# A macaron layer's attention loop: TensorE does the level of 16 ahead of the output projection, and the PSUM banks are handed out in that sequence

**Profile.** One profiled execution on the slowest core, in us unless ns is written; L12 is line 12 of the kernel. 1 busy time (PEld: TensorE's weight loads), 2 busy tenths in 40 slices (PEclk: granted clock), 3 DMA queues, 4 the chain that ended last, 5 costly groups with the idle time before them and its releaser, 6 DMA issues. The chain is left out here.

```text
span 1118.9 us, 23474 instructions
## 1 busy us (share of the span) xinstructions
PE 935.3 (84%) x7416; PEld 764.8 (68%) x7417; DVE 753.5 (67%) x1787; ACT 418.5 (37%) x783; POOL 546.3 (49%) x723
## 2 busy tenths in 40 slices
PE   3432999999993599999999999988642999999995
PEld 2331999999993256676757676767531899999995
DVE  4762677777673457979797988966432577777674
ACT  3631443344340255262635445341201344334442
POOL 3783344444443614557574848554233244444443
PEclk9999999999997699999999999998765899999998
DMA  8936321222210010002011020104412122222220
GB/s 283 323 132 261 125 58 55 57 56 61 68 50 24 19 39 20 2 2 78 30 47 46 30 76 0 59 1 149 173 58 99 47 60 55 57 57 59 61 66 12
DMA packets 42654, 82.64 MB, mean 74 GB/s; under 512 B 7838, under 2 KB 23390, under 8 KB 41696
## 3 DMA queue, kind: packets, MB, share of 16 engines
q1 hardware_dynamic: 33392, 50.90, 15.5%
q0 software_dynamic: 9200, 30.94, 7.1%
HBM read 48.46 MB, written 34.15 MB: 74 GB/s over the span
## 5 line engine op out<-in xcount | busy, mean ns | idle before, releaser
L733 PE MATMUL ps_y<-wo_high,hidden_t_high 128*128 128x256 f32 x560 | 162.6, 290 | 5.3 <-DVE hidden_t_low L665 5.2
L733 PE MATMUL ps_y<-wo_high,hidden_t_low 128*128 128x256 f32 x560 | 158.4, 283 | 0.0
L733 PE MATMUL ps_y<-low,hidden_t_high 128*128 128x256 f32 x560 | 158.1, 282 | 0.0
L615 POOL TENSOR_TENSOR z_rstd<-z_var_eps,minus_half 128x1 f32<-128x1 f32 x70 | 49.9, 713 | 212.6 <-DVE z_var_eps L690 212.6
L1198 POOL TENSOR_TENSOR arena<-arena 128x512 f32<-128x512 f32 x80 | 111.2, 1421 | 35.9 <-DVE arena L1352 35.9
L733 PE MATMUL ps_h<-w_high,xn_t_high 128*128 x280 | 118.0, 421 | 1.1 <-issue 1.1
L733 PE MATMUL ps_h<-w_high,xn_t_low 128*128 x280 | 111.5, 398 | 0.0
L733 PE MATMUL ps_h<-low,xn_t_high 128*128 x280 | 111.4, 398 | 0.0
L733 PEld LDWEIGHTS ps_y<-wo_high,hidden_t_high 128*128 128x128 f32 x560 | 106.5, 190 | 6.7 <-issue 6.3
L817 ACT ACTIVATE hidden_t_high<-ps_ht 128x512 fp32r<-128x512 f32 x140 | 76.3, 595 | 92.1 <-PE ps_ht L765 92.1
L733 PEld LDWEIGHTS ps_y<-low,hidden_t_high 128*128 128x128 f32 x560 | 106.2, 190 | 0.0
(11 more groups left out here) (231 smaller groups left out, 2063.9 us busy)
## 6 DMA issues: line engine op xcount, KB each, us to landing
row<-rows_by_expert SPq DMA_DIRECT2D x70, 264.0 KB, 2.9
low<-low_weights POOLq DMA_DIRECT2D x5, 1024.0 KB, 10.6
rows<-in_L_attn_x SPq DMA_DIRECT2D x8, 512.0 KB, 7.4
arena<-in_L_ffn_W SPq DMA_DIRECT2D x4, 1024.0 KB, 12.1
arena<-in_L_ffn_b SPq DMA_DIRECT2D x8, 512.0 KB, 14.4
low_weights<-low SPq DMA_DIRECT2D x1, 4096.0 KB, 12.9
arena<-after_ffn SPq DMA_DIRECT2D x8, 512.0 KB, 4.2
row_out<-after_ffn SPq DMA_DIRECT2D x8, 512.0 KB, 4.0
```

The lines of the kernel that those rows point to most:

```text
L615: g.tensor_tensor(rs_z[p][:], ve_z[p][:], sh.lane[:, 0:1], ALU.pow).then_inc(s["z_rstd"], 1)
L733: m = mm.matmul(out_, lhs, rhs, start=first and n == 0, stop=last and n == 3 * len(pairs) - 1)
```

**Timings so far.**

| | us |
|---|---|
| device time, median of 3 (lowest, highest) | 1125.51 (1125.48, 1125.81) |
| the profiled execution: time, span | 1120.61, 1118.9 |
| one round of the loop, from one near band of TensorE to the next (547.99 to 599.78) | 51.79 |
| TensorE busy in 545 to 597 | 50.47 of 52 |
| VectorE busy in the same stretch | 44.85 of 52 |
| ScalarE, GpSimd busy in the same stretch | 23.64, 33.40 of 52 |
| granted TensorE clock in the same stretch | 1.00 |
| TensorE idle ahead of the output projection for the gate product, all rounds | 19.9 in 12 waits |

**Reference program.**

```python
r = xr @ Wr;  k = xk @ Wk;  v = xv @ Wv
g = jax.nn.silu(xg @ Wg)
w = time_decay + jnp.tanh(xw @ time_decay_w1) @ time_decay_w2
...
y = jnp.einsum('bhj,bhji->bhi', r_t, S) + jnp.sum(r_t * u * k_t, axis=-1, keepdims=True) * v_t
S = jnp.exp(-jnp.exp(w_t))[..., None] * S + k_t[..., None] * v_t[..., None, :]
...
yn = ((y - mu) / jnp.sqrt(var + LN_EPS)).reshape(b, t, c) * ln_w + ln_b
return yn * g @ Wo
```

**Change tried.** The level of 16 stands ahead of the output projection in TensorE's program, and its entry in the list of banks stands ahead of the projection's two. By the list, level 16 had banks 4 and 5 and the projection banks 1 and 2. Now level 16 has banks 2 and 3, and the projection banks 4 and 5. All other outputs keep their banks. VectorE's and ScalarE's programs keep their order.

```diff
 FILLS += [("b", "g1", 1), ("b", "p8", 2), ("c", "yt0", 1), ("c", "yt1", 1)]
-FILLS += [("a", "m4", 2), ("a", "d1", 1), ("c", "o0", 1), ("c", "o1", 1), ("b", "p16", 2)]
+FILLS += [("a", "m4", 2), ("a", "d1", 1), ("b", "p16", 2), ("c", "o0", 1), ("c", "o1", 1)]
 FILLS += [("a", "k0", 1), ("a", "k1", 1), ("b", "p32", 2), ("a", "r0", 1), ("a", "r1", 1), ("c", "zt0", 1)]
@@
                         pe.wait_ge(s["xs_made"], 10 * i + 12)
                         by_columns("d1", i + 1, head, sh.dw1[:, :, 0:DLORA], xs[W_])
+                    if b:
+                        band(i, 16)
                     if c:
                         pe.wait_ge(s["gated"], i)
                         project_rows("o", i - 1, yt, sh.wm["Wo"])
-                    if b:
-                        band(i, 16)
```

**Forecast.** The prediction took mostly TensorE to bound the loop, idle 1.24 us of a 51.8 us round. Six rounds at about 2.5 us (15 us) plus some 3 us for the last made 18 us: 1143 us, between 1134 and 1148.

**Effect.** The kernel now needs 2.8% more time.

The changed kernel takes 1155.65 us (median of 4 runs, 1154.86 to 1161.03) against 1125.49 us: slower by a ratio of 1.0275, 95% interval 1.0212 to 1.0338. The profiled execution took 1154.86 us, with a span of 1153.1 us, 34.2 us more than the one of before.

The account below looks back on a forecast made before the run.

Parts of the forecast that it names:

- That level 16 has to wait for the copy of level 8, as it gets that level's banks: Ahead of level 16: VectorE empties those banks only after its gate product, at 575.9; the projection started at 574.79 before.
- the way to a gain: Copy of level 8 ends before TensorE arrives; level 16 fills the 1.24 us gap in seven rounds: 1117 us; faster: 4%.
- That TensorE starts again 1.1 us later, waits 0.7 us for the doubling and 0.3 us for the copy, in all 2.5 us a round: From level 16 to the receptance projection: delays of 2.2 us, plus another 0.3 at the last doubling, about 2.5 a round.
- The three terms in the prediction: Per round: 1.1 us later start, 0.7 us ahead of level 32, 0.3 us ahead of the receptance projection; given as 2.2.
- With the same work to do: 2.0 for the level, 3.7 for the projection: Level 16 and output projection behind the new wait: durations stay 2.0 and 3.7 us, so the projection ends at 581.6.
- Six rounds and the last: Rounds counted: six with both parts at about 2.5 us give 15 us, the last some 3 us, 18 us in all.
- The last round: Last round with both parts: no key and receptance projections to hide behind, so some 3 us lost.

**Why the prediction was wrong.**

The forecast was 1143 us, between 1134 and 1148; the kernel took 1155.65. The direction was right and the size was not: 30 us slower, where 18 were forecast. A round below is one pass of the loop, some 52 us before the change, counted from 0; level 8 and level 16 are the recurrence's products of r and k in blocks of that size, and a doubling is VectorE's product of r and k with the decay between two levels.

**The main cause.** The change lets the level of 16 use the two PSUM banks of the level of 8. TensorE comes to it 2.0 to 2.5 us before VectorE has copied the level of 8 out, in a full round since VectorE does its gate product first. TensorE idles for that time, and then two things cost. The late start and the waits behind it make a round 2.5 us longer (54.13 us with the idle time partly filled by a repeated decay projection, 51.63 before). And the idle time makes TensorE's granted clock fall, so that level 16 and the output projection take 7.4 to 9.0 us instead of 5.7; that is 2.6 us a round (56.71 against 54.13). In round 0 level 16 and the key projection behind it take 9.0 us instead of 5.7. With VectorE's copy moved ahead of its gate product, and all else of the change kept, TensorE idles 0.5 us there, the clock holds in rounds 1 to 6, and the kernel took 1122.29 us: the wait is the root of both.

**That level 16 has to wait for the copy of level 8, as it gets that level's banks: right.** TensorE was through with the work ahead of level 16 at 587.5 us and the copy ended at 589.8, so the way to a gain, by which the copy is through first, was closed. With the new order of the matmuls but every output in its bank of before, the kernel took 1124.84 us. With the new banks and the old order, rounds 1 to 5 kept their 51.63 us. It takes both. In this kernel a matmul waits for the reader of its bank's last content, whichever that was, so the list decides for whom. The Trainium skill, "PSUM — Partial Sum Buffer", section "PSUM bank collisions raise a hardware error", asks for semaphores by bank and quadrant between the engines. No run here drops such a wait.

**That TensorE starts again 1.1 us later, waits 0.7 us for the doubling and 0.3 us for the copy, in all 2.5 us a round: right.** With the clock held up by the repeated decay projection, TensorE starts again 28.04 us behind the round's first matmul, where it was 26.80, a difference of 1.24 us; the waits are 0.88 and 0.28 us, that ahead of the last transposes grows by 0.2 us, and the round is 2.50 us longer. The three terms in the prediction add up to 2.1 us and not to 2.2, a slip that changes little.

**"With the same work to do: 2.0 for the level, 3.7 for the projection": this is the step that failed.** I took matmul durations of before over as if they were fixed, and put the granted clock at nothing in the sum. They hold at the full clock alone: behind the new wait the level took 2.2 to 3.5 us and the projection 5.0 to 6.4. By the prediction's own times the idle time grows from 1.2 to 2.4 us, and I did not ask what TensorE does after an idle time of that length. The trace of before had a warning in the last part of the loop, where the projection takes 5.10 us:

```profile
784.59 1.97 PE L1511 MATMUL banks<-ident,yn 128*128 128x128 f32 x8 [6.06 <-POOL yn L1220]
788.79 5.10 PE L1528 MATMUL banks<-Wo,yn_t 128*128 128x256 f32 x16 [2.23 <-DVE yn_t L1460]
```

It does not single out the 2.23 us, as TensorE was slow already behind the 6.06 us (1.97 us for transposes that take 1.09 in a full round). The cleaner warning is the idle time of 2.04 us shown below, with a clock of 1.00 ahead of it. As an estimate, 1.4 us a round from the row with 5.10 us, in six rounds, would have given 1151 us, and with level 16 slow as well more.

**Six rounds and the last: one round was left out, one was counted with the wrong sign.** Round 0 has no output projection, and I counted nothing for it; it lost 4.0 us, since level 16 follows the decay projection there in either order and now waits 1.96 us for the copy. The waits around level 16 grow by 0.7 us (1.96 us for the copy; before, 0.66 ahead of level 16 and 0.62 ahead of the key projection), and the slow matmuls cost 3.3 us. Round 6 was to lose 2.5 and came out 1.2 us shorter. Before the change it had a clock fall of its own:

```profile
749.02 0.87 PE L1619 MATMUL banks<-ident,RK 128*128 128x128 f32 x6 [2.04 <-DVE RK L1319]
...
750.39 3.48 PE L1651 MATMUL banks<-v,weights 128*128 128x64 f32 x16
```

These are rows of the kernel before; its granted clock was 1.00 in the 5 us ahead of them and 0.57 in the 16 us from 749. An idle time of 2.04 us stands ahead of the transposes, where it is 0.29 us in the other rounds, and the outputs then take 3.48 us instead of 2.00. After the change that wait is 0.33 us:

```profile
782.27 0.87 PE L1619 MATMUL banks<-ident,RK 128*128 128x128 f32 x6 [0.33 <-DVE RK L1319]
...
783.65 2.00 PE L1651 MATMUL banks<-v,weights 128*128 128x64 f32 x16
```

With the order alone it was 0.51 us, and round 6 fell from 58.23 to 51.15 us. The longer wait comes from VectorE's last doubling, which takes 2.98 us there and 1.23 in a full round. The difference of 1.75 us is that of the waits (2.04 against 0.29). Before the change it starts while GpSimd is in an addition (line 1228):

```profile
745.98 2.98 DVE L1319 TENSOR_TENSOR RK<-RK,block_decay 128x1024 f32<-128x1024 f32 x1 [2.77 <-PE banks L1606]
745.53 2.35 POOL L1228 TENSOR_TENSOR row_out<-row_out,half_beta 128x1024 f32<-128x1024 f32 x1
```

After the change that addition starts at 782.36, behind the doubling (780.95 to 782.22, 1.27 us). That the two get in each other's way is suggested by these rows and not tested.

**The last round: 3 us forecast, 4 to 6 measured.** Without a decay projection TensorE waits 3.5 us there for the copy, and 4.3 us for the doubling, where it was 2.2 and 2.4 us. The rest of the kernel took 4.0 us more with the clock held in the rounds and 6.0 us more with the change. But with the copy moved ahead, where the wait for the doubling is 4.3 us as well, it took 0.3 us more, and with the order alone 10.2. As the clock in that part varies between runs, the figure is rough.

**The sum.** The clock costs 3.3 us in round 0 (from its rows), and 12.9 in rounds 1 to 5 and 3.1 in round 6 (the changed kernel against the same with the decay projection done three times), 19.3 us in all. The waits cost 0.7, 12.5 and 4.0 us in round 0, rounds 1 to 5 and the rest; against the kernel before, round 6 gives back 4.2 us with the clock held, as the fall that it had is gone. That makes 32.3 of the 34.2 us between the traces; the other 2 us lie in the rest.

**What to carry to other kernels.**

Where buffers are handed out in a rotation, moving an instruction in the order changes whose buffer it inherits; read off the former reader and the time that it is done, before any gain from a filled gap is counted. A new idle time of TensorE has to be priced with the matmuls behind it: look in the trace for other idle times of that length and for what the same matmuls take after them. And if a wait can't be taken away, the engine that ends it may be reordered (here 1.25 us of copy ahead of 2 us of product), which was worth 33 us of the changed kernel. The same move in the kernel before, where TensorE waits for the product and not for the copy, cost 13 us (1138.97).

**What was not expected of the hardware.**

The clock falls after idle times of about 2 us, and not always. In rounds 0 to 6, idle times of up to 1.25 us never brought a fall ahead of level 16 or the output projection; one of 1.55 to 1.61 us did in three of six rounds of one execution; those of 1.96 to 2.5 us did in all seven rounds of the changed kernel, but one of 2.18 us in another kernel did not. What decides between these was not tested. A fall behind the same place costs 1.6 or 3.3 us (level 16 and projection together 7.36 or 9.0 us against 5.7).

A fall can outlast the idle time by far. At the end of round 6 of the kernel before, TensorE was busy for 15.98 of the 16 us from 749 on, behind an idle time of 2.04 us, and the granted clock of these 16 us was 0.57.

The same useless work that TensorE repeats can make a kernel faster. With the decay projection done three times in each round the changed kernel gained 19.4 us, though its round 0 started 3.5 us later (402.72 against 399.17).
